# Layer-norm statistics, powers, normalised rows and weights of a feed-forward stage computed within the attention before it

### What is the reference?

```python
def _layernorm(x, axis=-1, eps=1e-05):
    m = jnp.mean(x, axis=axis, keepdims=True)
    v = jnp.var(x, axis=axis, keepdims=True)
    return (x - m) / jnp.sqrt(v + eps)

# _L0_ffn_ref, N_ITERS = 30
def step(h, _):
    h = h + 0.01 * jnp.tanh(h)
    h = h * jax.nn.sigmoid(h)
    h = _layernorm(h, ln_w, ln_b)
    h = jnp.einsum('bsc,dc->bsd', h, W) + b
    return (h, None)

x = x + _L0_gnn_ref(_layernorm(x, axis=-1), adj, adj, ...)
x = x + _L0_ffn_ref(_layernorm(x, axis=-1)[None], L0_ffn_ln_w, L0_ffn_ln_b, L0_ffn_W, L0_ffn_b)[0]
x = x + _L1_gnn_ref(_layernorm(x, axis=-1), adj, L1_gnn_W1, L1_gnn_W2, L1_gnn_b)
x = x + _L1_ffn_ref(_layernorm(x, axis=-1)[None], ...)[0]
```

### Which lines change?

Statistics, moments and most of the normalised rows go into VectorE's order of the attention's tiles; the powers go among GpSimd's gathers; the folded weights are made at the head of `attend`, from loads queued there. GAP_VALUES, the value gathers made before the store of the edge logits is waited for, goes from 8 to 4, and that store is issued after the first of two copies. f0 is allocated earlier and also serves as a buffer of adjacency rows. `dense_attend` redoes statistics and normalisation for its own rows, and loads its recurrent weights only when such a row exists. The load of poly_w2 moves into `finish`; the block `ffn_weights` is gone.

```diff
@@ -45,9 +45,10 @@
 LAST_CELL = NODES * NODES - 1.0
 POOL_CONSTS = 12
 EARLY_VALUES = 36
-GAP_VALUES = 8
+GAP_VALUES = 4
 VALUE_QUADS = 4
 CHUNKS = 3
+NORMAL_FROM = TILES - 12
 QUAD_GATHERS = 16 * QUAD * CHUNKS
 WIDE = C + 2 * HEADS
 EPS = 1e-5
@@ -223,7 +224,8 @@
...
-        a = [k.sb(f"adj_rows{i}", [P, NODES], stack=st) for i in range(BUFFERS)]
+        a = [k.f0[:, :, :].rearrange("p t c -> p (t c)")]
+        a += [k.sb(f"adj_rows{i}", [P, NODES], stack=st) for i in range(1, BUFFERS)]
...
@@ -859,7 +861,7 @@
 
     def __init__(self, k, d, stack, banks, acc):
         self.k, self.d, self.acc = k, d, acc
-        self.rows_sb = k.sb("d1_rows", [P, NODES], stack=stack)
+        self.rows_sb = k.f0[:, :, :].rearrange("p t c -> p (t c)")
         self.mask = [k.sb(f"d1_mask{i}", [P, NODES], BF16, stack=stack) for i in range(2)]
         self.ident_bf = k.sb("ident_bf", [P, P], BF16, stack=stack)
         self.hwa = k.sb("d1_hwa", [P, TILES, 2 * HEADS], stack=stack)
@@ -1064,6 +1066,13 @@
             k.sb(f"att_{what}", [P, 3 * C], stack=st) for what in ("wih_e", "whh_e", "wih_n", "whh_n"))
         own = [k.sb(f"own_h{i}", [P, 2, C], stack=st) for i in range(2)]
         bias_all = [k.sb(f"att_bias_all{i}", [P, 5 * C], stack=st) for i in range(2)]
+        wt, ln_w, ln_b, b_row = k.ffn_in
+        w_scaled, mean_row = k.sb("ffn_w_scaled", [P, C], stack=st), k.sb("ffn_ones_mean", [P, P], stack=st)
+        ln_b3, bias3 = k.sb("ffn_ln_b3", [P, 3], stack=st), k.sb("ffn_bias3", [3, C], stack=st)
+        w1t, bk = k.sb("poly_w1t", [KPOLY, C], stack=st), k.sb("poly_bk", [KPOLY, C], stack=st)
+        f_loaded, f_scaled, f_averaged, f_made = (
+            k.sem("ffn_loaded"), k.sem("ffn_w_scaled_s"), k.sem("ffn_averaged"), k.sem("ffn_weights_made"))
+        f_var, f_rstd = k.sem("ln1_var"), k.sem("ln1_rstd")
         new_rows = k.sb("att_new_bias_rows", [3, 2 * C], stack=st)
         new_bias = k.sb("att_new_bias", [3, 2 * C], BF16, stack=st)
         ready_w, columned, biased = k.sem("att_w_ready"), k.sem("att_w_columned"), k.sem("att_new_biased")
@@ -1072,6 +1081,7 @@
         bank_h = k.ps("att_bank_h", [P, 512], st)
         bank_g = [k.ps(f"att_bank_g{i}", [P, 2, BANK], st) for i in range(2)]
         bank_e = k.ps("att_bank_e", [P, 512], st)
+        bank_mean, bank_bias, bank_poly = bank_g[0][:, 1, 0:C], bank_g[1][0:3, 0, 0:C], bank_s[:, 0:C]
         bank_w = k.bank_six
         dense = DenseLogits(k, d, st, [bank_g[i][:, 0, :].bitcast(BF16)[:, 0:BANK] for i in range(2)],
                             [bank_s[:, 0:2 * HEADS], bank_h[:, 0:2 * HEADS]])
@@ -1103,13 +1113,14 @@
         @block.sync
         def _(sp):
             dense.sync(sp)
+            sp.wait_ge(packed, 1)
+            sp.dma_start(k.e_dram.rearrange("(p t) c -> p t c", t=TILES), e_pack[:, :, :]).then_inc(stored, 16)
             sp.wait_ge(packed, 2)
-            sp.dma_start(k.e_dram.rearrange("(p t) c -> p t c", t=TILES), e_pack[:, :, :]).then_inc(stored, 16)
             sp.dma_start(k.ecol_dram.rearrange("c (p t) -> p c t", t=TILES), e_col[:, :, :]).then_inc(col_stored, 16)
             t1 = k.t1_dram.rearrange("(p t) c -> p t c", t=TILES)
-            wt, ln_w, ln_b, b_row = k.ffn_in
-            for to, of in ((wt, "ffn_wt"), (ln_w, "ln_w"), (ln_b, "ln_b"), (b_row, "ffn_b")):
-                sp.dma_start(to[:, :], d[of]).then_inc(k.ffn_loaded, 16)
+            for to, of in ((wt[:, :], "ffn_wt"), (ln_w[:, :], "ln_w"), (ln_b[:, :], "ln_b"), (b_row[:, :], "ffn_b"),
+                           (w1t[:, :], "w1t"), (bk[:, :], "bk"), (k.poly_w1[:, 0:KPOLY], "w1")):
+                sp.dma_start(to, d[of]).then_inc(f_loaded, 16)
             for m in range(PAIRS):
 
                 wait_from(sp, done, 2 * (m - 1))
@@ -1139,9 +1150,19 @@
             fetch(2)
             value_gathers(k, d, pool, range(values[0], values[1]))
             fetch(3)
+            def power(q):
+                pool.wait_ge(f_var, q + 1)
+                nc.gpsimd.tensor_tensor(k.rstd[:, quad_of(q)], k.var[:, quad_of(q)], k.minus_half[:, quad_of(q)],
+                                        ALU.pow).then_inc(f_rstd, 1)
+
             for q in range(4, QUADS):
                 fetch(q)
+                power((0, 1, 2, 4)[q - 4])
                 value_gathers(k, d, pool, range(values[q - 3], values[q - 2]))
+                if q == QUADS - 2:
+                    power(3)
+            for q in range(5, QUADS):
+                power(q)
 
         @block.scalar
         def _(act):
@@ -1228,6 +1249,15 @@
             nc.vector.tensor_copy(e_pack[:, :, :], k.e6[:, :, 0:HEADS]).then_inc(packed, 1)
             nc.vector.tensor_copy(e_col[:, :, :], k.e6[:, :, :].rearrange("p t c -> p c t")).then_inc(packed, 1)
             link(nc.vector.tensor_scalar(far[:, :, :], k.key[:, :, :], 0.0, FAR, ALU.is_le, ALU.mult))
+            dve_.wait_ge(f_loaded, 16 * 7)
+            nc.vector.tensor_scalar(w_scaled[:, :], wt[:, :], ln_w[:, 0:1], None, ALU.mult).then_inc(f_scaled, 1)
+            nc.vector.memset(mean_row[:, :], 1.0 / C).then_inc(f_scaled, 1)
+            nc.vector.tensor_scalar(ln_b3[:, :], k.ones[:, 0:3], ln_b[:, 0:1], None, ALU.mult).then_inc(f_scaled, 1)
+            dve_.wait_ge(f_averaged, 3)
+            nc.vector.tensor_copy(k.poly_w1[:, KPOLY:], bank_poly)
+            nc.vector.tensor_tensor(k.ffn_wc[:, :], w_scaled[:, :], bank_mean, ALU.subtract)
+            link(nc.vector.tensor_copy(bias3[:, :], bank_bias))
+            three_parts(k, link, "ffn_bias", bias3[:, :], k.ffn_bias[:, :], st).then_inc(f_made, 1)
             for cell, whh in enumerate((whh_e, whh_n)):
                 b = bias_all[cell]
                 dve_.wait_ge(columned, cell + 1)
@@ -1337,8 +1367,24 @@
             spread_edges(0)
             for h in range(4):
                 add_second(0, h)
+            def statistics(t):
+                dve_.wait_ge(done, t + 1)
+                tile_stats(k, k.x, slice(t, t + 1))
+                if t % QUAD == QUAD - 1:
+                    layer_moments(k, dve_, link, f_var, slice(t - QUAD + 1, t + 1))
+
+            def normal_row(t):
+                dve_.wait_ge(f_rstd, t // QUAD + 1)
+                nc.vector.tensor_scalar(k.f0[:, t, :], k.x[:, t, :], k.mean[:, t:t + 1], k.rstd[:, t:t + 1],
+                                        ALU.subtract, ALU.mult)
+
             for t in range(TILES):
                 q = t // QUAD + 1
+                if t >= 2:
+                    statistics(t - 2)
+                if t >= NORMAL_FROM:
+                    normal_row(2 * (t - NORMAL_FROM))
+                    normal_row(2 * (t - NORMAL_FROM) + 1)
                 if t >= 1:
                     inner(t - 1)
                 if q < QUADS and t % QUAD == 3:
@@ -1356,14 +1402,24 @@
                         blend(t - 1, number)
                     if number < 4 and t + 1 < TILES:
                         add_second(t + 1, number)
+            statistics(TILES - 2)
             inner(TILES - 1)
             for number in range(5):
                 blend(TILES - 1, number)
+            statistics(TILES - 1)
+            for t in range(2 * (TILES - NORMAL_FROM), TILES):
+                normal_row(t)
 
         @block.tensor
         def _(pe):
             neighbour_sums(k, pe, QUADS - 1)
             dense.tensor(pe)
+            pe.wait_ge(f_loaded, 16 * 7)
+            nc.tensor.matmul(bank_poly, w1t[:, :], bk[:, :], start=True, stop=True).then_inc(f_averaged, 1)
+            pe.wait_ge(f_scaled, 3)
+            nc.tensor.matmul(bank_mean, mean_row[:, :], w_scaled[:, :], start=True, stop=True).then_inc(f_averaged, 1)
+            nc.tensor.matmul(bank_bias, ln_b3[:, :], wt[:, :], start=True, stop=False)
+            nc.tensor.matmul(bank_bias, k.ones[0:1, 0:3], b_row[:, :], start=False, stop=True).then_inc(f_averaged, 1)
             pe.wait_ge(w_in, 16 * WEIGHTS)
             for cell, whh in enumerate((whh_e, whh_n)):
                 nc.tensor.matmul(bank_g[cell][:, cell, 0:3 * C], k.ones[:, :], whh[:, :],
@@ -1423,6 +1479,7 @@
                 pe.wait_ge(put_u, t + 1)
                 nc.tensor.matmul(out[1][:, 0:3 * C], support[:, :], wih_n[:, :], start=False, stop=True).then_inc(gated, 1)
 
+            pe.wait_ge(f_made, 1)
             rows_of(0)
             edges_of(0)
             for t in range(TILES):
@@ -1461,6 +1518,11 @@
         cells = Cells(k, st, "d2_gru", 1, [k.ps("d2_bank_s", [P, BANK], st)], [k.ps("d2_bank_h", [P, 512], st)],
                       [k.ps("d2_bank_g", [P, 2, BANK], st)])
...
@@ -1501,7 +1563,7 @@
                 nc.vector.tensor_tensor(diag, diag, k.not_ident[:, :].rearrange("p (q o) -> p q o", o=1),
                                         ALU.mult).then_inc(undiag, 1)
                 dve_.wait_ge(undiag, rank + 1)
-                link = Link(dve_, dve, rank * (2 + 4 * HEADS))
+                link = Link(dve_, dve, rank * LINKS)
```

(50 more changed lines are left out.)

### What does the profiler show before the change?

One profiled execution on the slowest core, in us unless ns is written; L12 is line 12 of the kernel. 1 busy time (PEld: TensorE's weight loads), 2 busy tenths in 40 slices (PEclk: granted clock), 3 DMA queues, 4 the chain that ended last, 5 costly groups with the idle time before them and its releaser, 6 DMA issues.

```text
span 1306.0 us, 23694 instructions
## 1 busy us (share of the span) xinstructions
PE 1094.2 (84%) x5786; PEld 733.1 (56%) x5796; DVE 1047.1 (80%) x4724; ACT 824.5 (63%) x1655; POOL 880.3 (67%) x970
## 2 busy tenths in 40 slices
PE   5768776249999870999999999999999996589898
PEld 4424333235565540777777777777764443356665
DVE  5656757247887657999999999999999996598997
ACT  2756563027666532999999999999953442244443
POOL 3147777677777602999999999999963334756540
PEclk9775576559999985999999999999999998698989
DMA  9899995310000001000000000000000000212110
GB/s 345 358 394 345 379 394 168 66 25 10 14 14 10 13 23 67 2 0 0 0 0 0 0 0 0 0 0 0 0 2 17 17 17 25 51 43 58 39 47 17
DMA packets 37973, 96.55 MB, mean 74 GB/s; under 512 B 20799, under 2 KB 27020, under 8 KB 33420
## 3 DMA queue, kind: packets, MB, share of 16 engines
q1 hardware_dynamic: 15496, 80.46, 15.6%
q0 software_dynamic: 12288, 13.10, 5.0%
q10 hardware_dynamic: 10116, 2.16, 1.0%
HBM read 89.14 MB, written 6.54 MB: 73 GB/s over the span
## 4 chain that ended last, share of the span: by engine, by line
PE 46%; DVE 10%; POOL 2%; issue 2%; ACT 1%; DMA 0%; DVEq 0%; POOLq 0%; ACTq 0%
PE bank L1817 19%; PE bank L1972 9%; PE bank L1806 8%; PE bank L1814 6%; DVE x L2188 4%; POOL yg L781 2%; PE bank L2311 1%; PE bank L2295 1%; DVE z L2133 1%; PE bank L1962 1%; DVE moe_h L2202 1%; DVE moe_stats L2167 0%; DVE x L2142 0%; DVE stats L161 0%; DVE z L2141 0%
## 5 line engine op out<-in xcount | busy, mean ns | idle before, releaser
L1817 PE MATMUL bank<-ffn_wc,ffn_turned 128*128 128x128 f32 x1920 | 278.9, 288 | 0.0
L1817 PEld LDWEIGHTS bank<-ffn_wc,ffn_turned 128*128 128x128 f32 x1920 | 233.1, 191 | 54.6 <-issue 54.6
L1784 POOL TENSOR_TENSOR ffn_rstd<-ffn_moments,minus_half 128x4 f32<-128x4 f32 x240 | 241.9, 1008 | 23.0 <-DVE ffn_moments L1773 18.3
L1764 DVE BATCH_NORM_STATS2 ffn_stats<-ffn_silu 128x6 f32<-128x128 f32 x960 | 199.6, 271 | 1.1 <-ACT ffn_silu L1731 1.1
L1791 POOL TENSOR_TENSOR ffn_scaled<-ffn_silu,ffn_rstd 128x384 f32<-128x384 f32 x240 | 198.9, 829 | 0.0
L1752 DVE SCALAR_TENSOR_TENSOR ffn_blend<-ffn_tanh,bank 128x512 f32<-128x512 f32 x232 | 159.6, 688 | 23.0 <-ACT ffn_tanh L1725 6.0
L1806 PE MATMUL bank<-ident,ffn_scaled 128*128 128x128 f32 x960 | 145.2, 274 | 24.1 <-POOL ffn_scaled L1791 24.1
L331 ACT ACTIVATE signs<-adj_rows 128x4096 bf16<-128x4096 f32 x32 | 115.3, 3617 | 58.8 <-DMA adj_rows<-in_adj 57.4
L1731 ACT ACTIVATE ffn_silu<-ffn_blend 128x512 f32<-128x512 f32 x240 | 151.1, 630 | 0.0
L781 POOL DMA_INDIRECT g<-t_rows,idx x96 | 93.1, 970 | 84.4 <-DVE idx L436 45.3
L1736 ACT ACTIVATE ffn_turned<-bank 128x512 f32<-128x512 f32 x240 | 143.4, 597 | 7.7 <-PE bank L1806 6.9
(11 more groups left out here) (340 smaller groups left out, 1914.0 us busy)
## 6 DMA issues: line engine op xcount, KB each, us to landing
adj_rows<-in_adj SPq DMA_DIRECT2D x32, 2048.0 KB, 13.8
x<-in_x SPq DMA_DIRECT2D x2, 1024.0 KB, 6.6
own_h<-t_rows SPq DMA_DIRECT2D x16, 128.0 KB, 2.2
y_rows<-y SPq DMA_DIRECT2D x8, 256.0 KB, 2.0
out<-x SPq DMA_DIRECT2D x8, 256.0 KB, 2.4
g<-t_rows,idx POOLq DMA_INDIRECT x96, 7.0
val<-in_adj,value_idx POOLq DMA_INDIRECT x96, 3.0
eg<-e_rows,idx POOLq DMA_INDIRECT x96, 2.5
```

What stands on the lines that cost most here:

```text
L1764: ins = nc.vector.bn_stats(stats[j % 2][:, q, 0:6], act_out[j % QUADS][:, q, :])
L1784: nc.gpsimd.tensor_tensor(rstd[j % 4][:, :], moments[j % 4][:, :, 1], k.minus_half[:, 0:QUAD], ALU.pow).then_inc(s_rstd, 1)
L1817: mm = nc.tensor.matmul(out, turned_sb[j % 2][:, q * C:(q + 1) * C], k.ffn_wc[:, :], start=False, stop=(q == QUAD - 1))
```

### How long did it take before?

| what | value |
|---|---|
| median, lowest, highest of three runs | 1308.66, 1307.8, 1312.0 us |
| the profiled execution, its span | 1307.7 us, 1306.0 us |
| busy, share of the span: PE, DVE, ACT, POOL | 84%, 80%, 63%, 67% |
| granted TensorE clock, mean | 0.882 |

### What did the forecast say?

Bounds: VectorE alone between attention and feed-forward loop; inside the attention a nearly full TensorE, and GpSimd's gathers before tile 28. Sum: 1308.7 - 23 + 7 + 1 + 4 = 1297.7 us; predicted 1297.5 us, 80% range 1291 to 1303.

### Did it help?

The edit hardly moved the run time (-0.48%).

The changed kernel takes 1299.88 us (median of 14 runs, 1296.3 to 1307.7) against 1308.35 us of the kernel before (14 runs, 1303.3 to 1318.9). The ratio is 0.9952, 95% interval 0.9932 to 0.9972. Forecast were 1297.5 us (1291 to 1303) and, by the sum, 11 us less; the ratio says 6.3 us, the medians 8.5 us.

The account below looks back on a forecast made before the run.

Parts of the forecast that it names:

- The serial stage is removed: Between attention and feed-forward loop: VectorE's weights stage, 494.79 to 513.54 us, goes, saving 18.8 us.
- VectorE has room for the work within the tiles: Attention tiles: rows and statistics fill VectorE's 1.06 us idle before the inner product; moments exceed it, costing about 1 us.
- Five powers (6.5 us) and a wait at the store (0.7 us), ahead of the last gather, delay the attention by 7 us: GpSimd's gather queue: powers at 1.01 us plus 0.30 us issue, and store idling, make the last four tiles 7 us later.
- The load of the recurrent weights, no longer waited for, saves 4 us: After the attention: weights ScalarE fetches from 485.41 us are no longer waited for; estimated 4 us less before the next block.
- Behind the last tile remain statistics, moments, a power and rows: End of the attention: the last tile's statistics, moments, one power and up to eight rows give back about 4 us.
- the forecast's net for the end of the attention: Last row of x to loop: about 23 us removed (stage 18.8, block change 0.3, weights 4), 4 us given back.
- the forecast's counter-case: VectorE late 1 us in each of twelve tiles, powers delay gathers, block change keeps 10.7 us: near 1311 us; slower 0.03.

### Why was the forecast near, and where its sum missed?

The change is faster because a serial stage, 18.8 us long, was taken from between the attention and the feed-forward loop. VectorE set the pace in it, with four powers of GpSimd's beside it and TensorE idle but for a few small products. The stage's statistics and normalised rows went into slots in which VectorE waited anyway. The span from the last row of x to the loop's first tanh fell from 29.7 to 14.5 us. With statistics, powers and rows put back behind the last tile, and everything else as changed, the span was 27.7 us and the kernel took as long as before (ratio 1.001, interval 0.998 to 1.004). The attention itself got 7.3 us longer in the change, so that 8.0 us are left in the two stretches that the change touches. The ratio of the times gives 6.3 us (3.7 to 8.9 by its interval), where 11 us had been forecast.

- **The serial stage is removed, 18.8 us.** Right; the stage is no longer in the trace.
- **VectorE has room for the work within the tiles, about 1 us in all.** Right: its idle time before the inner product went from 37.9 to 18.9 us, and back to 38.3 us when the work was put behind the last tile. With statistics and rows in the tiles but five powers out of GpSimd's queue, the attention took 235.7 us from first gather to last row of x; with nothing in the tiles 234.2 us. The price was 1.5 us at most. That difference includes five reciprocals that stood in for the powers, and GpSimd's queue was 2.4 us shorter in the second trace, so it is not shown that VectorE's work cost anything.
- **Five powers (6.5 us) and a wait at the store (0.7 us), ahead of the last gather, delay the attention by 7 us.** Near in its total, with parts that missed and made up for each other. The queue became 8.1 us longer (201.6 to 209.8 us): five powers at 0.96 us each, 4.8 us, not 1.31 us each (two gathers with a power between them start 2.21 us apart instead of 1.25); the wait for the store, 2.05 us where a gap of 0.30 us had been, 1.75 us; and the same 156 gathers 1.6 us more busy. That the queue sets the attention's end is shown: with those five powers out of it, the last gather came 6.5 us and the last row of x 5.5 us sooner. The attention grew by 7.3 us, where 8 us had been forecast for powers, idle time and late tiles together.
- **The load of the recurrent weights, no longer waited for, saves 4 us.** Right: with the load and its wait put back the span grew by 4.5 us. (The time alone, 3.3 us more by the ratios, lies within the overlap of the intervals.)
- **Behind the last tile remain statistics, moments, a power and rows, about 4 us.** This is the step that failed. VectorE's part was well sized: it ended 3.4 us behind the last row of x. But the forecast took VectorE's last row for the end of the block. GpSimd's drain, its closing record in the block, which all engines waited for, went on until 504.06 us, 5.96 us behind the last power (498.10) and 4.8 us behind VectorE's last row (499.25). So what is given back there is 8.2 us and not 4. Before the change, too, the drain ran 6 us past the last gather, from 452.8 to 458.8 us, but the attention then went on until 484 us and nobody waited for it. With the factor of the last four tiles made by a reciprocal on VectorE, so that GpSimd is done 20 us earlier, the span fell from 14.5 to 9.4 us; the ratio to the kernel before fell from 0.995 to 0.992, with intervals that overlap.

So the forecast's net for the end of the attention was 23 - 4 = 19 us, and 15.3 us were measured; the difference is the drain's 4.8 us, less some 1 us by which the other terms came out better. What GpSimd waits for in those 6 us no run here tells, and the cause of the drain stays open. In the changed kernel the 14.5 us are 3.4 us of VectorE, 4.8 us more of the drain, 1.2 us in which semaphores are cleared and the engines meet, 0.8 us for reading the counter of dense rows, 3.8 us of TensorE's branch behind it, and 0.4 us to the tanh. So the block change did keep its 11 us, as the forecast's counter-case had feared, but not from one cause: the load's 4.5 us left and the drain's 4.8 us came.

### What carries over to other kernels?

Here, work moved out of a serial stage into slots in which its engine waited anyway was worth nearly the whole stage. The price came from another engine: ask whose queue the moved work enters. In GpSimd's queue of gathers, which had no slack, a power of 1.04 us lengthened the queue by 0.96 us each time. Before a small instruction is put last in a block, look at when each engine's drain ends, not when its last instruction does, and let an engine with a slow drain finish early. When two traces show the same idle time at a boundary, break it up by engine before calling it fixed: here 11 us stayed 11 us while one cause left and another came.

### What did the runs show of the hardware?

**GpSimd's drain.** At the end of the extraction and of the attention, blocks in which GpSimd had issued gathers, its drain ended 5.0 to 6.0 us after its last instruction: 244.3 to 249.3 us (extraction, a gather last), 452.8 to 458.8 (attention before, a gather last), 498.1 to 504.1 (attention after, a power last), 477.0 to 482.9 (the last quad's factor made on VectorE), 501.1 to 507.0 (all powers last). At the end of the last block, which also holds gathers, it was 8.0 us in the changed kernel (1276.8 to 1284.8, a power last), where nobody waited for it; so the size differs from block to block. At the end of the old weights stage, with four powers and no gather in the block, it ended at once. The rows before the change, attention first (its last gather ended at 452.78 us), then weights stage (its last power ended at 509.10 us):

```profile
L1039 POOLq DRAIN  x1: 21357/21357/21357, 437.4 to 437.4; - x1
```

```profile
L1589 POOLq DRAIN  x1: 6661/6661/6661, 502.5 to 502.5; - x1
```

That the gathers are the reason is read from these blocks and wasn't tried by itself; 33 us between the last gather and the end of the last power (465.4 to 498.1 us, the power's end) didn't shorten it, so it isn't the landing of those gathers' data.

**TensorE's branch.** The jump over the skipped block for dense rows took TensorE 3.3 to 3.8 us in the five traces after the change and 3.4 us before, VectorE 0.06 us. With the recurrent weights out of the way it is, next to the drain, the longest piece of what is left between the last row of x and the feed-forward loop (3.8 of 14.5 us). The Trainium skill, "Runtime: NRT & Kernel Launch", section "Instruction fetch mechanics", says that a taken branch to a target outside the instructions already held forces a fetch of the target page before execution can go on. The trace agrees in kind: TensorE stands still at a taken branch, and the instruction queues move packets, none from 495 to 506 us and three during the branch (506.1 to 509.9 us). Which engine they serve, and how far each engine's jump goes, it doesn't show, so that this fetch is what the 3.8 us are is not shown. The DMA view of the changed kernel, 495 to 511 us:

```profile
q8 instruction: 2, 0.03, 1.1%
q14 instruction: 2, 0.02, 0.3%
```
